# The recurrent steps of an attention layer: velocity form replaced by a second-order recurrence, and the context term moved from TensorE to VectorE

## The diff under test

The velocity is no longer kept. With X = x / DT^2 the steps are X(n+1) = ALPHA X(n) - BETA X(n-1) + u, ALPHA = 2 - DT - DT^2, BETA = 1 - DT. X alternates between two buffers (`xf` and the space of `xs`). For each block and step VectorE does one `argument` over both halves (PSUM times DT^2, plus `cf`), one `position` (BETA times the prepared buffer, plus u) and, save in the last step, one `without_u`, which prepares ALPHA/BETA X(n) - X(n-1) for the step after. The first step has v = 0 and takes 1 - DT^2 times X plus u. The norm's scale and bias (`gb1`) are multiplied by 1/DT^2 on VectorE before ScalarE reads them, and the turned state is multiplied by DT^2 as it is added back. The bf16 parts, the products with the identity and GpSimd's subtractions are gone; Tanh is one operation of 128x1024.

```diff
     nc = k.nc
     W = CT * T
-    with stage(k, "i_s", ["dve", "var", "sd", "nd", "trc", "ctx", "cp", "cf", "hi", "rest", "mid", "parts", "trx", "xf",
-                          "mm", "arg", "u", "z", "xn", "w", "back", "added", "b2"],
-               [("xfb", B * W, F32), ("ub", B * W, F32), ("zb", B * W, F32), ("cfb", B * W, F32),
-                ("hib", B * T, BF16), ("midb", B * T, BF16), ("lob", B * T, BF16), ("rb", B * T, F32)] + STATS) as s:
-        xf, u, z, cf, wv = ([t_[:, b * W:(b + 1) * W] for b in range(B)]
+    ALPHA, BETA = 2.0 - DT - DT * DT, 1.0 - DT
+    with stage(k, "i_s", ["dve", "var", "sd", "nd", "trc", "ctx", "cp", "cf", "gb", "trx", "xf",
+                          "mm", "arg", "u", "y", "xn", "back", "added", "b2"],
+               [("xfb", B * W, F32), ("ub", B * W, F32), ("zb", B * W, F32), ("cfb", B * W, F32)] + STATS) as s:
+        xf, u, z, cf, xo = ([t_[:, b * W:(b + 1) * W] for b in range(B)]
                             for t_ in (s["xfb"], s["ub"], s["zb"], s["cfb"], xs))
-        hi, mid, lo, rest = ([t_[:, b * T:(b + 1) * T] for b in range(B)]
-                             for t_ in (s["hib"], s["midb"], s["lob"], s["rb"]))
+        even_odd = xf, xo
 
         @s.block.gpsimd
         def _(pool):
             clear_retired(k, pool)
             pool.wait_ge(late.loaded, late.loads)
             nc.gpsimd.partition_broadcast(late.b2[:, :], late.b2[0:1, :], P).then_inc(s["b2"], 1)
-            for b in range(B):
-                pool.wait_ge(s["hi"], b + 1)
-                nc.gpsimd.tensor_tensor(rest[b], cf[b][:, T:W], hi[b], ALU.subtract).then_inc(s["rest"], 1)
-            for b in range(B):
-                pool.wait_ge(s["mid"], b + 1)
-                nc.gpsimd.tensor_tensor(lo[b], rest[b], mid[b], ALU.subtract).then_inc(s["parts"], 1)
 
         @s.block.tensor
         def _(pe):
@@ -3192,12 +3187,6 @@
                     mm.then_inc(s["cp"], 1)
 
             def step(n, b):
-                for q, part in enumerate((hi, mid, lo)):
-                    if n == 0 and q == 0:
-                        pe.wait_ge(s["parts"], b + 1)
-                    if n and q == 0:
-                        pe.wait_ge(s["u"], 2 * (B * (n - 1) + b) + 2)
-                    nc.tensor.matmul(s.ps[:, 2 * b + 1, :], c.identb[:, :], part[b], start=q == 0, stop=False)
                 if n:
                     pe.wait_ge(s["xn"], B * (n - 1) + b + 1)
                 else:
@@ -3205,8 +3194,8 @@
                 for m in range(CT):
                     for f in range(CT):
                         mm = nc.tensor.matmul(s.ps[:, 2 * b + m, :], wx[:, f * C + m * P:f * C + (m + 1) * P],
-                                              xf[b][:, f * T:(f + 1) * T], start=m == 0 and f == 0, stop=f == CT - 1)
-                    mm.then_inc(s["mm"], 1)
+                                              even_odd[n % 2][b][:, f * T:(f + 1) * T], start=f == 0, stop=f == CT - 1)
+                mm.then_inc(s["mm"], 1)
 
             turn_context(0)
             turn_context(1)
@@ -3221,7 +3210,6 @@
             turn_state(2)
             turn_state(3)
             pe.wait_ge(s["cf"], 2 * B)
-            pe.wait_ge(s["hi"], B)
             step(0, 0)
             step(0, 1)
             pe.wait_ge(s["xf"], 2 * B)
@@ -3231,12 +3219,12 @@
                 for b in range(B):
                     step(n, b)
             for b in range(B):
-                pe.wait_ge(s["u"], 2 * B * (STEPS - 1) + 2 * b + 2)
                 pe.wait_ge(s["xn"], B * (STEPS - 1) + b + 1)
                 for j in range(TPB):
                     for i in range(CT):
                         last = nc.tensor.transpose(s.ps[:, 2 * b + j // 2, j % 2 * C + i * P:j % 2 * C + (i + 1) * P],
-                                                   xf[b][:, i * T + j * P:i * T + (j + 1) * P], c.ident[:, :])
+                                                   even_odd[STEPS % 2][b][:, i * T + j * P:i * T + (j + 1) * P],
+                                                   c.ident[:, :])
                 last.then_inc(s["back"], 1)
 
         @s.block.scalar
@@ -3251,18 +3239,12 @@
                     act.wait_ge(s["cp"], 2 * b + m + 1)
                     nc.scalar.activation(cf[b][:, m * T:(m + 1) * T], s.ps[:, 2 * (b % 2) + m, :], ACT.Identity,
                                          bias=bi[:, m:m + 1]).then_inc(s["cf"], 1)
-                act.wait_ge(s["cf"], 2 * b + 2)
-                nc.scalar.copy(hi[b], cf[b][:, T:W]).then_inc(s["hi"], 1)
 
             def turned_state(b):
                 for i in range(CT):
                     act.wait_ge(s["trx"], 2 * b + i + 1)
                     nc.scalar.activation(xf[b][:, i * T:(i + 1) * T], s.ps[:, 6 + i, :], ACT.Identity,
                                          scale=gb1[:, i:i + 1], bias=gb1[:, CT + i:CT + i + 1]).then_inc(s["xf"], 1)
-
-            def middle(b):
-                act.wait_ge(s["rest"], b + 1)
-                nc.scalar.copy(mid[b], rest[b]).then_inc(s["mid"], 1)
 
             turned_context(0)
             turned_context(1)
@@ -3272,23 +3254,18 @@
             turned_context(2)
             context_out(1)
             turned_context(3)
+            act.wait_ge(s["gb"], 1)
             turned_state(0)
             context_out(2)
             turned_state(1)
             context_out(3)
-            middle(0)
-            middle(1)
             turned_state(2)
             turned_state(3)
-            middle(2)
-            middle(3)
             for n in range(STEPS):
                 for b in range(B):
                     at = B * n + b
                     act.wait_ge(s["arg"], at + 1)
-                    nc.scalar.activation(u[b][:, 0:T], u[b][:, 0:T], ACT.Tanh).then_inc(s["u"], 1)
-                    act.wait_ge(s["mm"], 2 * at + 2)
-                    nc.scalar.activation(u[b][:, T:W], s.ps[:, 2 * b + 1, :], ACT.Tanh).then_inc(s["u"], 1)
+                    nc.scalar.activation(u[b], u[b], ACT.Tanh).then_inc(s["u"], 1)
 
         @s.block.vector
         def _(dve):
@@ -3297,34 +3274,43 @@
             for b in range(B):
                 plain_norm(k, ch, s, x, xs, b).then_inc(s["nd"], 1)
 
+            dve.wait_ge(late.loaded, late.loads)
+            nc.vector.tensor_scalar(gb1[:, :], gb1[:, :], 1.0 / (DT * DT), None, ALU.mult).then_inc(s["gb"], 1)
+
             def argument(n, b):
-                dve.wait_ge(s["mm"], 2 * (B * n + b) + 1)
-                if n:
-                    dve.wait_ge(s["z"], B * (n - 1) + b + 1)
-                nc.vector.tensor_tensor(u[b][:, 0:T], s.ps[:, 2 * b, :], cf[b][:, 0:T], ALU.add).then_inc(s["arg"], 1)
-
-            def move(n, b):
+                dve.wait_ge(s["mm"], B * n + b + 1)
+                if n == 0:
+                    dve.wait_ge(s["cf"], 2 * b + 2)
+                else:
+                    dve.wait_ge(s["xn"], B * (n - 1) + b + 1)
+                nc.vector.scalar_tensor_tensor(u[b].rearrange("p (m n) -> p m n", m=CT), s.ps[:, 2 * b:2 * b + 2, :],
+                                               DT * DT, cf[b].rearrange("p (m n) -> p m n", m=CT), ALU.mult, ALU.add
+                                               ).then_inc(s["arg"], 1)
+
+            def position(n, b):
                 at = B * n + b
-                dve.wait_ge(s["u"], 2 * at + 2)
-                if n:
-                    dve.wait_ge(s["w"], at - B + 1)
-                    nc.vector.tensor_tensor(z[b], u[b], wv[b], ALU.add).then_inc(s["z"], 1)
+                old, new = even_odd[n % 2][b], even_odd[(n + 1) % 2][b]
+                dve.wait_ge(s["u"], at + 1)
+                if n == 0:
+                    dve.wait_ge(s["trx"], 2 * b + 2)
+                    nc.vector.scalar_tensor_tensor(new, old, 1.0 - DT * DT, u[b], ALU.mult, ALU.add).then_inc(s["xn"], 1)
                 else:
-                    dve.wait_ge(s["xf"], 2 * b + 2)
-                    nc.vector.tensor_tensor(z[b], u[b], xf[b], ALU.subtract).then_inc(s["z"], 1)
-                dve.wait_ge(s["z"], at + 1)
-                dve.wait_ge(s["mm"], 2 * at + 2)
-                nc.vector.scalar_tensor_tensor(xf[b], z[b], DT * DT, xf[b], ALU.mult, ALU.add).then_inc(s["xn"], 1)
-                if n + 1 < STEPS:
-                    dve.wait_ge(s["trx"], 2 * b + 2)
-                    dve.wait_ge(s["xn"], at + 1)
-                    nc.vector.scalar_tensor_tensor(wv[b], z[b], 1.0 - DT, xf[b], ALU.mult, ALU.subtract
-                                                   ).then_inc(s["w"], 1)
+                    dve.wait_ge(s["y"], at - B + 1)
+                    nc.vector.scalar_tensor_tensor(new, new, BETA, u[b], ALU.mult, ALU.add).then_inc(s["xn"], 1)
+
+            def without_u(n, b):
+
+                at = B * n + b
+                old, new = even_odd[n % 2][b], even_odd[(n + 1) % 2][b]
+                dve.wait_ge(s["xn"], at - B + 1)
+                dve.wait_ge(s["mm"], at - B + 1)
```

(8 more changed lines are left out.)

## What the kernel has to compute

```python
xs = _ln(x, g1, b1).reshape(b * s, d)
vs = jnp.zeros_like(xs)

def step(carry, _):
    xs, vs = carry
    u = jnp.tanh(ctx @ w_ctx + xs @ w_x + b_inl)
    vn = vs + DT * (u - xs - vs)
    xn_ = xs + DT * vn
    return ((xn_, vn), None)
(xs, vs), _ = jax.lax.scan(step, (xs, vs), None, length=NUM_ITERS)   # 8 steps, DT = 0.1
x = x + xs.reshape(b, s, d)
```

## The kernel as it stood

| | |
|---|---|
| time, median of 3 runs | 2116.67 us (2115.79 to 2121.64) |
| the profiled execution: time, span | 2117.82 us, 2115.7 us |
| stage `inertial_steps` | about 1809.8 to 1978.5 us of the span |
| 1850 to 1900 us: PE, DVE, ACT busy; granted clock | 49.84, 48.45, 13.40 of 50 us; 1.00 |
| 1900 to 1950 us: PE, DVE, ACT busy; granted clock | 49.89, 48.38, 12.28 of 50 us; 1.00 |
| Tanh of 128x512 from SBUF (L3289), from PSUM (L3291) | 631 ns, 580 ns |
| product with the identity, bf16, 128x512 (L3200) | 379 ns modelled, x3 a block |
| two casts of the middle part (L3265) ahead of the last state activations | 1.13 us, at 1831.76 |
| VectorE's 128x1024 operation that reads PSUM, elsewhere (L2456) | 1220 ns |

### Its profile

One profiled execution on the slowest core, in us unless ns is written; L12 is line 12 of the kernel. 1 busy time (PEld: TensorE's weight loads), 2 busy tenths in 40 slices (PEclk: granted clock), 3 DMA queues, 4 the chain that ended last, 5 costly groups with the idle time before them and its releaser, 6 DMA issues. The chain is left out here.

```text
span 2115.7 us, 24507 instructions
## 1 busy us (share of the span) xinstructions
PE 1818.4 (86%) x8480; PEld 1007.8 (48%) x8548; DVE 1449.8 (69%) x2814; ACT 859.9 (41%) x1496; POOL 268.6 (13%) x349
## 2 busy tenths in 40 slices
PE   7779989795388999969999988989878998899797
PEld 6534545442262333334455565657634554444365
DVE  5377787546957777749876456679776665499724
ACT  1245445358616666641221113422245555522332
POOL 3001112100001111121010000000014445100200
PEclk9889999898698999979999999999979999999899
DMA  6143121000014221300000010000033232000000
GB/s 220 38 94 76 45 73 46 1 0 0 10 50 105 75 68 53 110 16 0 1 0 0 1 45 1 1 20 1 1 99 87 67 87 72 1 0 0 1 11 30
DMA packets 88861, 85.02 MB, mean 40 GB/s; under 512 B 13717, under 2 KB 83875, under 8 KB 88484
## 3 DMA queue, kind: packets, MB, share of 16 engines
q1 hardware_dynamic: 88740, 83.46, 14.1%
HBM read 62.44 MB, written 20.97 MB: 39 GB/s over the span
## 5 line engine op out<-in xcount | busy, mean ns | idle before, releaser
L1233 ACT ACTIVATE a_pt<-a_ps 128x512 f32<-128x512 f32 (+1 forms) x608 | 327.2, 579 | 267.2 <-PE a_ps L661 132.8
L966 DVE TENSOR_REDUCE a_nmf<-a_ps 128x2 f32<-128x1024 f32 (+2 forms) x224 | 253.7, 1145 | 82.8 <-PE a_ps L644 41.5
L644 PE MATMUL a_ps<-a_ks_,a_qs 96*128 96x512 bf16 (+3 forms) x768 | 254.0, 343 | 45.6 <-DVE a_nmf L966 12.0
L661 PE MATMUL a_ps<-a_qs,a_ks_ 128*128 128x512 bf16 (+3 forms) x711 | 228.3, 328 | 3.5 <-POOL a_qs L1283 1.9
L2116 PE MATMUL m_r_ps<-m_wq,m_r_xfb 128*128 128x512 f32 x384 | 174.8, 602 | 1.8 <-DVE m_r_prod L2456 1.8
L682 PE MATMUL a_ps<-a_pt,a_vsb 128*32 128x512 f32 (+3 forms) x1536 | 163.6, 498 | 7.2 <-POOL a_pt L1290 4.2
L661 PEld LDWEIGHTS a_ps<-a_qs,a_ks_ 128*128 128x128 bf16 x768 | 75.0, 98 | 178.5 <-ACT a_pt L1233 83.0
L1283 POOL COPY a_qs<-a_mrow 32x2048 bf16<-32x2048 bf16 x48 | 91.6, 1908 | 533.4 <-ACT a_mrow L1171 533.3
L956 DVE CUSTOM_DVE_ANT_0 a_ps<-a_ps,a_maskb 128x128 f32<-128x128 f32 (+3 forms) x256 | 118.8, 520 | 37.6 <-PE a_ps L644 28.8
L644 PEld LDWEIGHTS a_ps<-a_ks_,a_qs 96*128 96x128 bf16 x768 | 74.7, 99 | 120.7 <-DVE a_nmf L966 43.0
L3207 PE MATMUL i_s_ps<-i_s_xfb,i_wx 128*128 128x512 f32 x256 | 115.1, 592 | 0.0
(11 more groups left out here) (490 smaller groups left out, 3454.7 us busy)
## 6 DMA issues: line engine op xcount, KB each, us to landing
a_qs<-a_scratch SPq DMA_DIRECT2D x288, 64.0 KB, 2.9
a_ks_<-a_scratch SPq DMA_DIRECT2D x288, 64.0 KB, 3.0
a_scratch<-a_hib SPq DMA_DIRECT2D x48, 128.0 KB, 1.8
a_scratch<-a_midb SPq DMA_DIRECT2D x48, 128.0 KB, 1.8
a_scratch<-a_lob SPq DMA_DIRECT2D x48, 128.0 KB, 1.7
tok_x1b<-in_xT SPq DMA_DIRECT2D x2, 2048.0 KB, 9.8
m_wq<-in_m_wqkv SPq DMA_DIRECT2D x1, 3072.0 KB
tok_x0b<-in_xT SPq DMA_DIRECT2D x4, 512.0 KB, 7.5
```

Source lines behind the costliest of these rows:

```text
L644: mm = nc.tensor.matmul(s.ps[:, bank, o:o + W], qs[x.g][0:R, j * T + t * P:j * T + (t + 1) * P], ks[x.g][0:R, j * T:j * T + W], start=True ...
L661: mm = nc.tensor.matmul(s.ps[:, bank, o:o + W], ks[x.g][:, j * T + kt * P:j * T + (kt + 1) * P], qs[x.g][:, j * T + q0:(j + 1) * T], start ...
L966: nc.vector.tensor_reduce(nm[x.par][:, first:first + n_], scores, AX.X, ALU.max).then_inc(s["mx"], 1)
L1233: nc.scalar.activation(to, copy_rows(s.ps[:, bank, 0:heads * (T - q0)], T - q0), ACT.Exp).then_inc(s["ex"], 1)
```

## Forecast, written ahead of the run

VectorE was taken to bound the steps, at 3.61 us a block for 4.32. The steps save 22 us (138.5 to 116.4), work ahead 1.5: 2116.7 - 23.5 = 2093 us, range 2087 to 2100.

## Measured

The kernel now needs 1.3% less time.

The changed kernel takes 2092.83 us, median of 4 runs (2090.11 to 2097.36), against 2119.15 us of the kernel before, median of 4 runs (2115.79 to 2124.02): ratio 0.987, 95% interval 0.9852 to 0.9888. It is faster by 26 us. The predicted 2093 us lies almost on it, but the forecast was a saving of 23.5 us from 2116.67 us, the median of three runs of the kernel before; with a fourth run, of 2124.02 us, that median is 2.5 us higher, so the saving was forecast some 3 us short.

A forecast was written before the change was run, and what follows sets the result against it.

The forecast's parts named there:

- What bounds the steps: In the eight recurrent steps: VectorE sets the pace, 4.32 us a block before and 3.61 after, TensorE just under it.
- The new distance on VectorE: In one block of one step: three VectorE operations remain, argument 1.14, position 1.14 + 0.19, combination 1.14, together 3.61 us.
- the position, 1.14 + 0.19: VectorE's position operation in each block: 1.14 us plus 0.19 because the next operation reads its result.
- 104.6: In the steps: first argument of the last step, reached after a second argument at 7.1 and 27 distances of 3.61 us.
- the 116.4 forecast: First f32 product to end of the last position: 116.4 us, from 138.5 before, saving 22 us.
- The last step: End of the steps, nothing prepared for a next: 3.61, twice 2.28, then argument, Tanh and position, 3.6 us.
- Forecast 3.44 us a block: TensorE in the steps: three bf16 products fewer a block, eight f32 passes starting every 0.43 us, 3.44 us a block.
- the Tanh of 1024 columns: In each block of the steps: about 1.1 us by the two halves, hidden under VectorE.
- Ahead of the steps: Before the steps: casts and GpSimd's subtractions go; two middle casts (1.13 us) precede the state's last activations; 1.5 us saved.
- The rescaling of the norm's factors: Ahead of the steps: it fits in just before the factors are read.
- The way to slower: In the steps: TensorE waits a little, its clock halves, blocks take 6.9 us, kernel about 2198 us; slower overall: 0.02.

## Review

### Why the prediction was right, and where it was short

The main cause of the gain is that the change shortened both engines' share of a step together: VectorE's from 4.32 to 3.53 us a block and TensorE's from 4.08 to 3.43, over 32 blocks. VectorE and TensorE run the steps side by side, and the pace is set by the slower of them. That took 24.6 of the 26.0 us by which the profiled executions differ.

Each row below is a kernel that was run. "Context on VectorE alone" drops the bf16 parts and their products with the identity and adds the context over both halves on VectorE, but keeps z, state and w. "Recurrence alone" has the new steps on VectorE, but keeps the bf16 parts, their products and both Tanh. The last one is the whole change with three bf16 products of 128x512 put back into every block on TensorE, their result unused.

| kernel | VectorE needs | TensorE needs | pace of a block | first product to last position | median |
|---|---|---|---|---|---|
| before | 4.32 us | 4.08 us | 4.32 us | 138.5 us | 2119.15 and 2120.26 us |
| context on VectorE alone | 4.86 us | 3.43 us | 4.86 us | 156.1 us | 2135.45 us |
| recurrence alone | about 3.0 us | 4.08 us | 4.08 us | 132.0 us | 2113.93 us |
| whole change | 3.53 us | 3.43 us | 3.53 us | 113.9 us | 2092.83 us |
| whole change, three bf16 products put back | 3.53 us | 4.08 us | 4.08 us | 133.7 us | 2112.06 us |

Alone, the parts change the steps by +17.6 and -6.5 us; together by -24.6. Their effects do not add, because each part alone leaves or makes one engine the slower: with the context on VectorE alone, TensorE waits up to 1.16 us a block for the new state, from the eighth block on; with the recurrence alone, VectorE waits 1.00 us a block for the products. (The 3.0 us are the distances 0.60, 1.25 and 1.14 of an argument of 512 columns, a position and a combination. That kernel never ran at them, nor did the last one at 3.53.)

Point by point:

- **What bounds the steps.** The prediction said that VectorE sets the pace at 4.32 us a block with TensorE just under it, and would do so at a shorter distance after the change. Right: the trace after has 3.53 and 3.43 us, and with the three products alone put back the pace became 4.08 us and the kernel took 2112.06 us.
- **The new distance on VectorE.** Forecast 3.61 us (argument 1.14, position 1.14 + 0.19, combination 1.14), measured 3.53. The mis-sized term is "the position, 1.14 + 0.19": I took 0.19 us for a result that the next operation waits for, from the pair state and w, where it had been 1.33 us. It came out 1.25. The pair z and state in the kernel before already showed 1.25. With the two waits ahead of the combination exchanged, it became 1.32 us and the block 3.59 to 3.60. From the first f32 product to the first argument of the last step, 27 of these distances among them, it was 102.3 us (1834.17 to 1936.45) where 104.6 was forecast. That is nearly all of the 2.5 us by which the steps were faster than the 116.4 forecast.
- **The last step**, in which VectorE prepares nothing for a next one. Forecast 3.61, twice 2.28 and 3.6 us; measured 3.53, 2.26, 2.27 and 3.56. Right, but by little: VectorE's 2.27 us is less than TensorE's 3.43, so here it makes good what it had fallen behind. TensorE's last block starts at 1940.61 (1944.04 less 3.43), and in the first block the argument started 3.64 us after the first product (1834.17 to 1837.81), so by this estimate the last argument could start at 1944.25 at the earliest. It started at 1944.51.
- **TensorE.** Forecast 3.44 us a block, measured 3.43; the Tanh of 1024 columns forecast as about 1.1 us, measured 1.06 and hidden.
- **Ahead of the steps.** Forecast 1.5 us, measured 2.4. I counted the casts but not the first block's own products with the identity, which stood ahead of the first f32 product and take about 0.65 us (three at 0.215 us, the 4.08 less 3.43 us of a block). The rescaling of the norm's factors fitted in, as forecast: it started at 1823.63 and the activation that needs it at 1823.82. One trace cannot hold this term to better than about 1.6 us. From the stage's first statistics to the first f32 product it was 23.2 us in the kernel after, but 23.9 with two waits of VectorE exchanged, where all work ahead of the steps is the same. It was 24.8 with the context on VectorE alone, where the granted clock was still 0.50 from 3 to 5 us into the stage; in the kernel after it was 1.00 by then.
- **The way to slower.** The forecast rival was that TensorE would now wait a little in each block and that its granted clock would fall. Neither came: TensorE did not wait at all, and the clock stayed 1.00. The first new state was ready at 1843.60 and TensorE took it at 1847.91, 4.3 us later; VectorE falls behind by 0.10 us a block, 2.7 us in 27, which is less. With the context on VectorE alone TensorE did wait, 1.11 to 1.16 us in each block from the eighth on, and the clock still was 1.00 up to 1984 us; only behind that, as TensorE turned the state back with gaps of up to 2.43 us, was it 0.50.
- **The hit on the total** to 0.2 us is luck: a saving forecast 2.8 us too small met a starting time that was 2.5 us too low, 2116.67 us of three runs where four give 2119.15.

### What to carry to other kernels

Where two engines are both nearly full in a loop, write down what each needs for one turn and take the larger; a part of a change that relieves one engine and burdens the other is to be judged only together with what relieves the other. Then look at where the loop ends. Here VectorE has 0.10 us a block over TensorE after the change, but it makes this good in the last step: the last argument starts only about 0.3 us after TensorE's products allow it (an estimate from 1944.51 and 1944.25). So a further cut of VectorE's distance alone would bring about 0.3 us in all, not 0.10 us in each of the 32 blocks; no run has tried it. Read the cost of a dependence from the pair whose waits are built like the new ones, not from the largest one in the trace.

### What the runs showed of the hardware that was not expected

In these steps a wait of VectorE for its own previous result cost 0.11 us when another, already fulfilled wait stood behind it, and 0.18 to 0.19 us when it was the last ahead of the operation: 1.14 us between the starts of 1024-column operations without such a wait, 1.25 and 1.32 or 1.33 with it. The exchange of two lines of waits alone moved the steps from 113.9 to 115.9 us. Why the order matters is not shown by any of these runs.

The Trainium skill ("VectorE: DVE Perf Modes", section "The DRAIN you can't avoid") has measured a chain of copies with a semaphore after each and with one after the last only, and says that "the semaphore costs nothing extra here". It does not say what a wait for that semaphore costs. Every VectorE operation of these steps sets a semaphore, also those followed by the next start after 1.14 us; where the next one waits for it, the distance is 1.25 to 1.33 us, so here it is the wait that costs. The same section says that a next operation that is not held starts earlier; with that the trace agrees, as starts 1.14 us apart lie under a duration of 1.22.
